# One vision tower on one core: 21 instead of 22 expert tiles, a TensorE prefix in the token sort, and four moved pieces of work

### What is the reference?

```
tok:      patches of 16x16x3, RMS norm over an image, 768 -> 192, RMS norm over an image
layer 0:  x += attention(norm(x))          12 heads of 16, own token masked out, softmax
          x += gated attention(norm(x))    3 heads of 64 (one after a 3-tap convolution), causal;
                                           a 192->32->3 gate keeps 2 of 3 heads, softmax of their shares
layer 1:  x += attention(norm(x))          12 heads; scores + q . pos_k[i-j] + pos_q[i-j] . k
          x += expert(norm(x))             top 1 of 4 experts, 192 -> 768 -> gelu -> 192
```

### What does the change do?

Seven edits. (1) The expert stage has 21 tiles: NM is worked out from the 2304 real tokens, the padding's one-hot rows are set to zero and its ids to a hole. (2) The running count over tiles in the sort is a second matmul into the same PSUM region, with a masked matrix made ahead of layer 1; tile counts are rounded by adding and subtracting a large float; the tiles' experts are worked out after the permutation. (3) GpSimd does the norm's power for pair a between two operations of the gate's weights. (4) In a step of layer 0 two of the six pixel products of tile 0 are issued ahead of the gated attention's transposes. (5) In layer 1 the attention's value products stand between the two halves of the value projection, and ScalarE copies their result ahead of the exponentials. (6) VectorE takes one of the two copies of each group of high key terms. (7) `finish` uses another PSUM bank in its transposes and waits at other places; five `keep_clock` matmuls around the first steps of layer 1 are dropped.

```diff
-NM = (NT_TOK + NE * (TM - 1)) // TM
+NM = (B * NTOK + NE * (TM - 1)) // TM
...
+ROUND_UP, ROUND_BIG = TM / 2 - 0.5, 1.5 * 2.0 ** 23 * TM
...
-        TURN0, TURN1 = (6, 7, 2), (0, 1, 6)
+        TURN0, TURN1, TURN_LAST = (6, 7, 2), (0, 1, 6), (6, 5, 2)
...
 tensor, embed
-            def embed(i, u):
+            def embed(i, u, lo=0, hi=KF):
...
-                for k in range(KF):
+                for k in range(lo, hi):
...
+                if hi < KF:
+                    return
...
 tensor, step
                     if not first:
                         pe.wait_ge(sem["l1_k_stored"], c)
+                    if n is not None:
+                        pe.wait_ge(sem["f_biased"], 2 * c + 1)
+                        embed(n, 0, 0, 2)
                     ffn_turn(c)
-                if n is not None:
-                    if a is not None and c is None:
+                    if n is not None:
+                        embed(n, 0, 2)
+                elif n is not None:
+                    if a is not None:
                         pe.wait_ge(sem["rms2_in"], a + 1)
                     embed(n, 0)
...
 tensor, finish
                 pe.wait_ge(sem["f_copied"], c + 1)
-                pe.wait_ge(sem["f_v_copied"], c + 1)
                 pe.wait_ge(sem["h2"], d + 1)
-                turn(b, TURN0)
+                pe.wait_ge(sem["biased"], b + 1)
+                turn(b, TURN_LAST)
...
+                pe.wait_ge(sem["f_v_copied"], c + 1)
                 transpose_norm(1, b)
...
 tensor, position terms
             for g in range(6):
-                pe.wait_ge(sem["rel_act"], 6 + max(0, g - 1))
+                if g >= 2:
+                    pe.wait_ge(sem["rel_act"], 6 + g - 1)
+                    pe.wait_ge(sem["rel_high"], g - 1)
+                if g == 0:
+                    pe.wait_ge(sem["rel_act"], 6)
                 high_terms(4 + 2 * (g % 2), kT_high, pq_pairs, g)
...
 tensor, step1
-                    front_v(slab("v1"), V1)
+                    front_v(slab("v1"), V1, (0,))
                 if b is not None:
                     pe.wait_ge(sem["pT_ready"], 3 * (NP + b) + 3)
                     values(NP + b, 0)
+                if a is not None:
+                    front_v(slab("v1"), V1, (1,))
...
-            keep_clock(1, 2)
+            keep_clock(1, 1)
             step1(0, None, None)
-            keep_clock(1, 3)
-            step1(1, 0, None, 5)
+            step1(1, 0, None, 4)
             step1(2, 1, 0)
...
 tensor, sort
-            nc.tensor.matmul(bank(0, 0)[0:TT, 0:NT * NE], w("before")[0:TT, :], oh_all, start=True, stop=True)
-            nc.tensor.matmul(bank(0, 1)[0:TT, 0:NT * NE], ones[0:TT, 0:TT], oh_all, start=True, stop=True)\
+            pe.wait_ge(sem["prefix_ready"], 4)
+            nc.tensor.matmul(bk(2)[0:cells, 0:TT], oh_all, ones[0:TT, 0:TT], start=True, stop=True)\
+                .then_inc(sem["count_ps"], 1)
+            nc.tensor.matmul(bk(0)[0:TT, 0:cells], w("before")[0:TT, :], oh_all, start=True, stop=False)
+            pe.wait_ge(sem["count_ready"], 1)
+            nc.tensor.matmul(bk(0)[0:TT, 0:cells], count_rows, prefix[:, 0:cells], start=False, stop=True)
+            nc.tensor.matmul(bk(3)[0:TT, 0:NE], count_rows, prefix[:, cells:cells + NE], start=True, stop=True)\
                 .then_inc(sem["rank_ps"], 1)
...
 tensor, expert tiles
-            with pe.Fori(1, NP - 1) as i:
+            with pe.Fori(1, NP - 2) as i:
                 tiles(i)
-            e0, e1 = expert_of(NM - 2), expert_of(NM - 1)
-            hidden(NP - 1, 1)
-            answer(NP - 1, 0, e0)
-            answer(NP - 1, 1, e1)
+            e0, e1, e2 = (expert_of(NM - 3 + n) for n in range(3))
+            turn_x(NP - 1, 0)
+            hidden(NP - 2, 1)
+            answer(NP - 2, 0, e0)
+            hidden(NP - 1, 0)
+            answer(NP - 2, 1, e1)
+            answer(NP - 1, 0, e2)
...
 vector, position terms
+            for g in range(6):
+                dve.wait_ge(sem["rel_ps"], 6 + g + 1)
+                V.tensor_copy(keys_high[:, 1, :, :, g * GROUP:(g + 1) * GROUP],
+                              bk(5 + 2 * (g % 2))[0:97, 0:GROUP * 72].rearrange("p (j h i) -> p i h j", j=GROUP, h=2))\
+                    .then_inc(sem["rel_high"], 1)
...
 vector, sort
+            dve.wait_ge(sem["count_ps"], 1)
+            V.tensor_copy(count_rows, bk(2)[0:cells, 0:TT]).then_inc(sem["count_ready"], 1)
+            sort_op(V.memset(e_start[:, 0:1], 0.0))
             dve.wait_ge(sem["rank_ps"], 1)
-            sort_op(V.tensor_copy(cnt3[0], by_expert(bank(0, 1)[0:TT, 0:NT * NE])))
-
-            sort_op(V.tensor_tensor(place3, by_expert(bank(0, 0)[0:TT, 0:NT * NE]), cnt3[0], ALU.subtract))
-            shift, now = 1, 0
-            while shift < NT:
-
-                sort_op(V.tensor_copy(cnt3[1 - now][:, :, 0:shift], cnt3[now][:, :, 0:shift]))
-                sort_op(V.tensor_tensor(cnt3[1 - now][:, :, shift:NT], cnt3[now][:, :, shift:NT],
-                                        cnt3[now][:, :, 0:NT - shift], ALU.add))
-                shift, now = 2 * shift, 1 - now
...
+            sort_op(V.tensor_scalar(e_tiles, bk(3)[0:TT, 0:NE], ROUND_UP, ROUND_BIG, ALU.add, ALU.add))
+            sort_op(V.tensor_scalar(e_start[:, 1:NE], e_tiles[:, 0:NE - 1], ROUND_BIG, None, ALU.subtract))
+            for e in range(2, NE):
+
+                sort_op(V.tensor_tensor(e_start[:, e:e + 1], e_start[:, e - 1:e], e_start[:, e:e + 1], ALU.add))
+
+            sort_op(V.tensor_tensor(place3, e_start.unsqueeze(2).broadcast_to([TT, NE, NT]),
+                                    by_expert(bk(0)[0:TT, 0:cells]), ALU.add))
...
-            sort_op(V.memset(reached[:, :, NM:NM + 1], 0.0))
-            sort_op(V.tensor_tensor(reached[:, :, 0:NM], spot.unsqueeze(2).broadcast_to([TT, NT, NM]),
-                                    tile_at.unsqueeze(1).broadcast_to([TT, NT, NM]), ALU.is_ge))
-            sort_op(V.tensor_reduce(spot_in, reached[:, :, 0:NM], AX, ALU.add))
-            sort_op(V.tensor_scalar(spot_in, spot_in, -float(TM), float(TM), ALU.mult, ALU.add))
-            sort_op(V.tensor_tensor(spot_in, spot_in, spot, ALU.add))
-            sort_op(V.tensor_tensor(in_tile, reached[:, :, 0:NM], reached[:, :, 1:NM + 1], ALU.subtract))
+            sort_op(V.tensor_scalar(tile_start, spot, -ROUND_UP, ROUND_BIG, ALU.add, ALU.add))
+            sort_op(V.tensor_scalar(tile_start, tile_start, ROUND_BIG, None, ALU.subtract))
+            V.tensor_tensor(spot_in, spot, tile_start, ALU.subtract).then_inc(sem["spot_ready"], 1)
+            sort_op(V.tensor_tensor(in_tile, tile_start.unsqueeze(2).broadcast_to([TT, NT, NM]),
+                                    tile_at.unsqueeze(1).broadcast_to([TT, NT, NM]), ALU.is_equal))
...
 scalar, position terms and step1
-                for q in range(2):
-                    last = A.activation(keys_high[:, q, :, :, g * GROUP:(g + 1) * GROUP],
-                                        bk(n + q)[0:97, 0:GROUP * 72].rearrange("p (j h i) -> p i h j", j=GROUP, h=2),
-                                        ACT.Copy)
-                last.then_inc(sem["rel_act"], 1)
+                A.activation(keys_high[:, 0, :, :, g * GROUP:(g + 1) * GROUP],
+                             bk(n)[0:97, 0:GROUP * 72].rearrange("p (j h i) -> p i h j", j=GROUP, h=2),
+                             ACT.Copy).then_inc(sem["rel_act"], 1)
...
+                if b is not None:
+                    copy_values(NP + b, 0)
                 if a is not None:
                     exponentials(NP + a, 1.0 / (3.0 * D) ** 0.5)
-                if b is not None:
-                    copy_values(NP + b, 0)
...
 gpsimd
-            def gate_weights(i):
+            def gate_weights(i, a=None):
...
                 G.tensor_tensor(g1of(13), g1of(12), mone[0:TT].unsqueeze(2), ALU.pow).then_inc(sem["gate_step"], 1)
+                if a is not None:
+                    power(0, a)
                 pool.wait_ge(sem["gate_step"], at + 3)
                 G.tensor_tensor(g1of(24, E0), g1of(16, E0), g1of(13).broadcast_to([TT, 2, E0]), ALU.mult)\
                     .then_inc(sem["gate_step"], 1)
...
             def step(n, a, b, c, first=False):
                 if c is not None:
-                    gate_weights(c)
-                if a is not None:
+                    gate_weights(c, a)
+                elif a is not None:
                     power(0, a)
```

More of the change, by code:

```diff
@@ L32 @@
 KH = HID // 128
-NM = (NT_TOK + NE * (TM - 1)) // TM
+NM = (B * NTOK + NE * (TM - 1)) // TM
 NOWHERE = float(2 ** 20)
 DIGIT = 64
-assert NM == NT and NT_TOK < DIGIT * 256
+assert NM == NT - 1 and NM % 2 == 1 and NT_TOK < DIGIT * 256
+assert B - (NT - 1) * GI == 1
+ROUND_UP, ROUND_BIG = TM / 2 - 0.5, 1.5 * 2.0 ** 23 * TM
 REL = 2 * NTOK - 1
@@ L95, in build @@
             gwsum f_w_step f_w_ready f_inv l1_q_ps l1_k_ps l1_q_stored l1_k_stored xnT_saved load_xnT
-            relT_ps rel_ps rel_dve rel_act rel_out load_rel
```

(73 more changed lines are left out.)

### What does the profiler show before the change?

The page is one execution under the profiler, slowest core; times in us unless marked ns, Lnnn a source line. Parts: engine busy times, 40 slices in busy tenths (PEclk is TensorE's granted clock), DMA queues, the critical chain, the costliest instruction groups (busy, mean ns, idle before and its releaser), DMA issues.

```text
span 677.5 us, 20764 instructions
## 1 busy us (share of the span) xinstructions
PE 610.8 (90%) x8004; PEld 544.0 (80%) x8005; DVE 411.7 (61%) x891; ACT 247.2 (36%) x676; POOL 268.6 (40%) x464
## 2 busy tenths in 40 slices
PE   7879899999999999998999779999998569999994
PEld 6769788898988988887777667889887339999994
DVE  4365766777776777866754475788785563244341
ACT  2233446445464454543443401554453102211210
POOL 3021725537264371734552002234321126676662
PEclk9668899999999999999999978999998869999997
DMA  7300011010010101000000162445551001111110
GB/s 258 135 24 22 21 30 42 11 39 28 21 41 18 39 10 39 10 10 2 13 11 12 41 203 70 123 140 156 170 162 62 20 16 40 51 58 58 54 40 10
DMA packets 22218, 39.13 MB, mean 58 GB/s; under 512 B 3632, under 2 KB 16115, under 8 KB 22046
## 3 DMA queue, kind: packets, MB, share of 16 engines
q1 hardware_dynamic: 18574, 29.40, 14.6%
q0 software_dynamic: 3168, 5.48, 2.8%
q10 hardware_dynamic: 432, 3.63, 1.4%
HBM read 27.76 MB, written 11.74 MB: 58 GB/s over the span
## 4 chain that ended last, share of the span: by engine, by line
PE 42%; DVE 18%; issue 15%; POOL 11%; DVEq 3%; ACT 3%; POOLq 1%; DMA 0%; ACTq 0%
PE ps L501 8%; PE ps L885 6%; PE ps L407 5%; PE ps L899 4%; PE ps L453 3%; DVEq L1420 3%; DVE col L975 3%; PE ps L614 3%; PE ps L423 2%; PE ps L769 2%; DVE sc_a L977 2%; PE ps L485 2%; POOL col L1757 2%; PE ps L473 1%; DVE big L1244 1%
## 5 line engine op out<-in xcount | busy, mean ns | idle before, releaser
L1746 POOL TENSOR_SCALAR col<-col 108x2 f32<-108x2 f32 x44 | 10.8, 246 | 154.8 <-DVE col L944 152.8
L885 PE MATMUL ps<-kT_all,big 96*128 96x128 f32 (+1 forms) x528 | 63.5, 276 | 2.1 <-DVE big L1403 2.1
L885 PEld LDWEIGHTS ps<-kT_all,big 96*128 96x128 f32 (+1 forms) x528 | 60.7, 191 | 4.5 <-DVE big L1403 4.4
L1727 ACT ACTIVATE big<-ps 128x384 f32<-128x384 f32 x44 | 21.6, 490 | 108.8 <-PE ps L885 108.8
L501 PE MATMUL ps<-kblk,qz 64*108 64x144 f32 x792 | 55.5, 292 | 0.0
L501 PEld LDWEIGHTS ps<-kblk,qz 64*108 64x108 f32 x792 | 50.4, 174 | 3.8 <-issue 2.3
L485 PE MATMUL ps<-wc,xnT_a 96*36 96x96 f32 (+1 forms) x1056 | 52.0, 256 | 0.0
L485 PEld LDWEIGHTS ps<-wc,xnT_a 96*36 96x36 f32 (+1 forms) x1056 | 48.4, 117 | 1.6 <-issue 0.2
L453 PE MATMUL ps<-tokc,xg 128*108 128x192 f32 x264 | 47.0, 328 | 1.4 <-DVE xg L1004 1.4
L1476 ACT ACTIVATE pTa<-ps 100x432 f32<-100x432 f32 x66 | 30.4, 530 | 45.1 <-PE ps L511 45.0
L899 PE MATMUL ps<-big 128*128 x264 | 46.4, 326 | 0.0
(11 more groups left out here) (222 smaller groups left out, 1394.1 us busy)
## 6 DMA issues: line engine op xcount, KB each, us to landing
x_sb<-x_in SPq DMA_DIRECT2D x22, 324.0 KB, 2.9
big<-moe_in SPq DMA_DIRECT2D x8, 672.0 KB, 5.3
wc<-w_in ACTq DMA_DIRECT2D x1, 2834.0 KB, 9.7
rel_scratch<-big SPq DMA_DIRECT2D x6, 445.5 KB
xg<-rel_scratch SPq DMA_DIRECT2D x11, 243.0 KB
rel_scratch<-xnT_c SPq DMA_DIRECT2D x11, 162.0 KB, 2.0
xnT_a<-rel_scratch SPq DMA_DIRECT2D x11, 162.0 KB, 2.3
h_rows<-hres SPq DMA_DIRECT2D x11, 162.0 KB
```

The costliest lines, as they stand in the source:

```text
L885: last = nc.tensor.matmul(bank(u, m // 3)[:, m % 3 * TM:(m % 3 + 1) * TM], w1_now[0:HC + c, u, c, m * 128:(m + 1) * 128], mxT[0:HC + c, u, ...
L1727: A.activation(hidT[:, u, half * 3 * TM:(half + 1) * 3 * TM], bank(u, half)[:, 0:3 * TM], ACT.Gelu).then_inc(sem["hid_ready"], 1)
```

### How fast was the old version?

| | |
|---|---|
| time, median of 3 (lowest to highest) | 674.87 us (674.46 to 677.43) |
| the profiled execution | 679.34 us, span 677.5 us |
| TensorE matmuls (PE) | 610.8 us busy, 90% of the span |
| VectorE (DVE) | 411.7 us, 61% |
| GpSimd (POOL) | 268.6 us, 40% |
| ScalarE (ACT) | 247.2 us, 36% |
| granted TensorE clock, mean | 0.939 of full |
| chain that ended last: PE, DVE, issue, POOL | 42%, 18%, 15%, 11% of the span |

### Did it help?

The kernel now needs 3.2% less time.

The changed kernel took 654.22 us (median of 4, 652.62 to 658.32) against 676.15 us (median of 4): a ratio of 0.9681, with a 95% interval of 0.962 to 0.9742. Timed a second time it took 655.63 us (median of 6) against 677.18 us (median of 11): 0.9698, interval 0.965 to 0.9746. So 17 to 26 us are gone; the medians say 21.9 and 21.5.

The account below looks back on a forecast made before the run. The prediction gave each stage its own limit and added gains stage by stage to 22.0 us: 674.87 - 22.0 = 652.9, put at 654 us for what the pipelines give back, 8 in 10 within 648 to 662.

Parts of the forecast that it names:

- The expert tile: Expert loop, a repeated TensorE sequence: a pair of tiles takes 10.22 us, so dropping one tile saves 5.1 us.
- The sort: Serial VectorE chain before the expert stage: 3.4 us from the running count, 1.3 us from roundings replacing comparisons, 4.7 us together.
- Layer 0: Layer-0 loop: 0.65 us of pixel passes moves into TensorE's wait before the transposes, 0.6 us in each of 8 steps, 4.8 us.
- The danger named: Layer 0: the earlier power makes GpSimd run into VectorE's long operations, costing some 2.3 us in each of 8 steps, about 676 us.
- Layer 1: Layer-1 loop: TensorE's 0.30 us wait per step, for a copy queued behind the exponentials, disappears; 9 steps, 2.7 us.
- The shared copies of the high key terms: Position terms: ScalarE's pair of copies, 0.96 us per group, alternates with the products; halving it saves about 1.5 us over six groups.
- The unused matmuls: Around layer 1's first steps: three unused matmuls of 2.37 us and two others go; counted 3.2 us, as less filling may delay the clock.
- The expectation written for the run that put them back: First steps of layer 1: paced by the position terms' load, so 30 to 33 us, whole time within 1 us of the changed kernel.

### Why the time fell by about 3%, and what the forecast got right and wrong

**The main cause.** The time went from 676.15 to 654.22 us (ratio 0.9681, 0.962 to 0.9742; a second series 0.9698) because four stages that nothing overlaps, or in which TensorE sets the pace, became shorter, each by about what its own limiting engine no longer does or waits for: the expert stage by one tile, the sort by a serial chain of VectorE operations, and a step of layer 0 and of layer 1 by a wait of TensorE that other products now fill. Each part was shown by undoing it alone. With the 22nd tile back the expert stage took 120.62 us instead of 115.2. With the old sort back the chain to the ids took 15.33 us instead of 10.44. With the pixel products together again a step of layer 0 took 28.74 us instead of 28.25. With the old order in layer 1 a step took 9.77 us instead of 9.48.

**The expert tile: right.** Forecast as half of a pair's 10.22 us, 5.1 us; undoing it cost 5.4 us. The tile put back held only holes, and it still paid for its passes. The whole stage is 5.8 us shorter between the two traces of before and after, the rest being unassigned.

**The sort: right.** Forecast 4.7 us, of which 3.4 for the running count; measured 4.8 between the traces and 4.9 with the old sort put back. From reading the counts to placing them went from 5.07 to 1.76 us, though a TensorE round trip was added. The gain reaches the end because the gather needs the ids: the first hidden product follows them by 5.7 to 6.5 us in all eight traces.

**Layer 0: right in kind, too large by a fifth.** The forecast was that a third of the pixel passes, 0.65 us, would move into TensorE's wait ahead of the gated attention's transposes, that the earlier power for the norm would make that wait longer, and that 0.6 us a step would follow. The step fell by 0.49 us, 3.4 us over the loop's seven steps, or 3.9 for the eight that the forecast counted, against 4.8. The wait is 0.52 us in the trace before, and with the power moved but the products together it is 0.50 us and the step is 28.74 us, exactly as before. So the power's move bought nothing by itself (the split with the power at its old place was not run), and the gain did not exceed the wait: after the change TensorE is busy for 28.05 of 28.24 us of a step, against 27.99 of 28.76, and has become the limit. The danger named, that the moved power would collide with VectorE's long operations and cost 2.3 us a step, did not come: GpSimd is busy for 13.73 us a step against 13.83. No run shows the 2.3 us.

**Layer 1: right.** Forecast 0.30 us a step for the wait behind the exponentials; measured 0.28 between the traces, and 0.29 with the wait of 0.31 us when the old order was put back. Over nine steps that is 2.5 us against 2.7.

**The shared copies of the high key terms: wrong.** The forecast took the alternation of products and ScalarE's copies for the limit and counted 1.5 us. The stretch from the first product of the position terms to the first unused matmul behind them took 40.70 us before, 40.27 to 42.28 in the six traces with shared copies (the changed kernel twice, and four kernels with another part undone), and 40.89 with the copies given back to ScalarE: nothing came. The step that failed was to price a wait without asking what would end next. The place of the stops tells it: in the two traces of the changed kernel TensorE stops with no semaphore to wait for, 0.96 to 2.9 us at a time, at fixed places of its unrolled program; before, it lost part of that time to the copies and stopped for 0.59 to 2.0 us at the same places, to within three matmul records. The first two places lie 126 to 128 records apart, with as many weight loads between them: with the waits among them the traces show 256 instructions before and 255 after. The third lies 512 records, four times 128, further on. The Trainium skill, "Runtime: NRT & Kernel Launch", section "Instruction fetch mechanics", says that an engine's program is refilled in blocks of 256 instructions. The distance agrees; that the cost of a boundary is "mostly hidden" does not hold for this stretch, where in the second trace one block follows another in 3.6 us (375.34 to 378.95) and its products need 2.65.

Two more things in the traces point the same way. The profile shows a DMA queue of kind "instruction", whose packets that precede the stops have 16384 bytes. The eight traces of this case hold 21 such stops of over 0.4 us, and each ends 1.19 to 1.61 us after one of these packets has landed: in the first trace of the changed kernel packets landed at 369.17, 372.89 and 393.18 us, and TensorE went on at 370.64, 374.25 and 394.67. And with the copies given back to ScalarE, which takes four waits out of TensorE's program there, the second and third stop stood two records, with their weight loads four instructions, later. That the blocks' arrival is the cause rests on these agreements; no run changed the supply of instructions itself.

**The unused matmuls: two thirds in the mean, the whole at like clock.** Forecast 3.2 us for dropping five; putting them back (with ScalarE's copies, which do not count) lengthened the first steps of layer 1 to 33.20 us from 31.0 in the mean of five traces (30.00 to 32.09): 2.2 us. Between the two traces with nearly one clock in that stretch (0.94 with the five matmuls, 0.93 without them and with the 22nd tile back) it is 33.20 against 30.00, the 3.2 us of the forecast. Filling less also left another wait open, which the forecast did not have: in two of the five traces TensorE waited 1.36 and 2.35 us for the loaded position terms, by way of VectorE's sum with them, and these are the two longest, 32.09 and 31.80. The expectation written for the run that put them back, that they would bring less than 1 us, was wrong.

**The new bank and the moved waits in the drain of layer 0 (`finish`): nothing.** The forecast had no term for them, and no gain shows. From the last scores of layer 0 to the first product of the position terms the kernel before took 47.32 us at a granted clock of 1.00. Two traces with the new order at 1.00 took 47.41 and 47.44, and the other five, at 0.94 to 0.99, took 47.97 to 49.73. Why the clock fell there in these five is open.

**The sum.** The parts as measured are 5.4 + 4.8 + 3.9 + 2.5 + 0 + 2.2 = 18.8 us (the layer-0 and layer-1 parts carried over from the loop's seven steps to the eight and nine of the forecast), against a forecast sum of 22.0 that was cut to 21 for what pipelines give back; 21.9 and 21.5 us were measured, with 17.2 to 23.7 as the interval of the second. The agreement of 654 with 654.22 is thus better than the steps deserve, and part of it is luck with TensorE's clock. Most executions are on record with their mean granted clock, and the times fall as it rises: the kernel before took 680.13 us at 0.939 and 669.09 at 0.958, the changed one 662.33 at 0.941 and 652.62 at 0.958. At equal clock the two lie 16.5 us (0.958), 16.6 (0.954, four executions against one) and 15.5 (0.952, one against one) apart, less than the parts add up to; much of the rest goes with the clock, whose mean was 0.948 over 18 executions of the kernel before and 0.954 over ten of the changed one. Whether the change itself raises it was not shown. The 4.3 us by which the first trace of the changed kernel led at about 45 us are no gain of it, since nothing that TensorE, VectorE, ScalarE or GpSimd do up to there was changed: the granted clock was 1.00 between 18 and 24 us in it, and 0.50 in the trace before and in the second trace after, whose first projection of the second pair stood at 49.72 us.

### What carries over to other kernels?

When a change has many parts, price each in its own stage by what ends last there, and undo each alone afterwards, reading stage lengths where whole times scatter by more than the part is worth. Filling a wait of the engine that sets the pace returns the wait and no more, and afterwards that engine is the limit. Compare whole times at like granted clock. Before counting a faster copy between bursts of short, unrolled matmuls, look for stops marked "issue" in the same stretch: they take up what the copy gives.

### What did the runs show of the hardware?

- In the changed kernel TensorE stopped at fixed places of unrolled code, 255 instructions or four times that apart, for 0.96 to 2.9 us with no semaphore to wait for, where it ran 126 products of 21 ns and their weight loads in 2.65 us. Over eight traces 21 such stops ended 1.19 to 1.61 us after a 16384-byte packet of the instruction queue had landed.
- With identical instructions the granted clock between 18 and 24 us was 1.00 in one execution and 0.50 in another of the same kernel, and the first layer-0 projection of the second pair of tiles started at 44.47 us in the one and at 49.72 in the other. The Trainium skill, "TensorE: Matmul & The Clock Gate", section "What you observe", says that the moment of the rise differs from run to run; these traces agree.
- An expert tile that holds no row at all cost 5.4 us, about as much as one of a pair of the loop (10.20 us for two).
